# Attention on 8 cores: the running maximum is taken from PSUM, and the row of maxima stays there

### What does this kernel compute?

```python
q = (x @ wq + bq).reshape(b, n, REDUCED)       # n = 2048, REDUCED = 64
k = (x @ wk + bk).reshape(b, n, REDUCED)
v = (x @ wv + bv).reshape(b, n, w)
energy = jnp.einsum('bnr,bmr->bnm', q, k)
attn = jax.nn.softmax(energy, axis=-1)
out = jnp.einsum('bnm,bmd->bnd', attn, v).reshape(b, c, h, w)
out = out @ wo + bo
return out + x
```

### What does the change do?

- `top_scores` reads the new tile from its PSUM bank, no longer from the ring; the first maximum of a unit still takes the first tile from the ring. A score matmul with k of 3 or more now also waits for the maximum that read its bank, two tiles earlier.
- The row of maxima stays in PSUM: `less_max` reads it there, and the copy into SBUF (`keep_row`) is gone. For this the two banks `max_ps` and `sum_ps` alternate by unit, and `fold_sums` writes into the unit's own bank once the last `less_max` of the unit is done.
- GpSimd's sum of a tile waits for `prob_low` of that tile (`s_prob_lo`), not for the second exponential (`s_prob`).

```diff
+        row_ps = [max_ps, sum_ps]
...
-                pool.wait_ge(s_prob, n + 1)
+                pool.wait_ge(s_prob_lo, n + 1)
...
-                nc.vector.tensor_tensor(key_max[:, :], place(u, t), before, ALU.max).then_inc(s_key_max, 1)
+                nc.vector.tensor_tensor(key_max[:, :], s_ps[k % 2][:, :], before, ALU.max).then_inc(s_key_max, 1)
...
-                nc.vector.tensor_reduce(neg_f[:, :], max_ps[0:2 * BK, 0:P].rearrange("p (k i) -> p i k", i=BK), AX.X,
+                nc.vector.tensor_reduce(neg_f[:, :], row_ps[u % 2][0:2 * BK, 0:P].rearrange("p (k i) -> p i k", i=BK), AX.X,
...
-            def keep_row(u):
-                if u > 0:
-                    dve.wait_ge(s_less, tiles(u))
-                dve.wait_ge(s_row_ps, u + 1)
-                nc.vector.tensor_copy(neg_row[:, :], max_ps[:, :]).then_inc(s_row, 1)
...
-                dve.wait_ge(s_row, u + 1)
-                nc.vector.tensor_tensor(prob[i][:, :], place(u, n % NT), neg_row[:, :], ALU.add).then_inc(s_less, 1)
+                dve.wait_ge(s_row_ps, u + 1)
+                nc.vector.tensor_tensor(prob[i][:, :], row_ps[u % 2][:, :], place(u, n % NT), ALU.add).then_inc(s_less, 1)
...
                 if k >= 2:
                     pe.wait_ge(s_kept, tiles(u) + k - 1)
+                if k >= 3:
+                    pe.wait_ge(s_key_max, sums(u) + k - 2)
...
                 pe.wait_ge(s_sum_turn, (u + 1) * SUM_TURNS)
-                nc.tensor.matmul(sum_ps[:, 0:NB], fold, block_sum, start=True,
+                pe.wait_ge(s_less, tiles(u) + NT)
+                nc.tensor.matmul(row_ps[u % 2][:, 0:NB], fold, block_sum, start=True,
```

More of the change, by code:

```diff
@@ L220, in attention_block @@
         s_row_ps = sem("s_row_ps")
-        s_row = sem("s_row")
         s_less = sem("s_less")
@@ L594, in invert_sums @@
                     rows = slice(a * BK, (a + 1) * BK)
-                    cols = sum_ps[rows, 0:NB].rearrange("p (j a) -> p j a", j=TPU)[:, :, a]
+                    cols = row_ps[u % 2][rows, 0:NB].rearrange("p (j a) -> p j a", j=TPU)[:, :, a]
                     nc.vector.reciprocal(inv_sum[rows, :], cols).then_inc(s_inv, 1)
@@ L631, in _ @@
                 if t == NT - 1:
-                    keep_row(FIRST)
                     less_max(0)
@@ L683, in _ @@
                         block_max(u + 1)
-                    if m == ROW_AT:
-                        keep_row(u + 1)
         @block.tensor
@@ L746, in gather_max @@
                 pe.wait_ge(s_turn, turns(u) + 3)
-                nc.tensor.matmul(max_ps[0:2 * BK, 0:P], block_top[:, :, :].rearrange("p a f -> p (a f)"), ident[:, :],
+                nc.tensor.matmul(row_ps[u % 2][0:2 * BK, 0:P], block_top[:, :, :].rearrange("p a f -> p (a f)"), ident[:, :],
                                  start=True, stop=True).then_inc(s_max_ps, 1)
@@ L752, in spread_row @@
                 pe.wait_ge(s_turn, turns(u) + 7)
-                nc.tensor.matmul(max_ps[:, :], ones_r[0:2 * BK, :].to_broadcast([2 * BK, P]),
+                nc.tensor.matmul(row_ps[u % 2][:, :], ones_r[0:2 * BK, :].to_broadcast([2 * BK, P]),
                                  neg_spread.rearrange("p f i -> p (f i)"), start=True, stop=True).then_inc(s_row_ps, 1)
```

### What did one profiled run look like?

How to read it: one execution, slowest core, us unless ns; L and a number is a source line. 1 busy time by engine, 2 the same in 40 slices (tenths; PEclk the granted TensorE clock), 3 DMA queues, 4 the chain that set the end, 5 groups by cost and what they waited for, 6 DMA issues and landing times.

```text
span 315.9 us, 3775 instructions; the slowest of 8 cores (312.0 to 315.9 us)
## 1 busy us (share of the span) xinstructions
PE 292.2 (93%) x1313; PEld 236.0 (75%) x1313; DVE 266.5 (84%) x339; ACT 142.4 (45%) x263; POOL 132.8 (42%) x90
## 2 busy tenths in 40 slices
PE   7949999999999799689999987999999699999994
PEld 6738878888777577568887765888777478888873
DVE  2578657768979999996999999699999969999964
ACT  3444656566266445234544553354454223542520
POOL 0064000000018546543565653436676342878840
PEclk9987999999999999999999997999999799999998
DMA  7802932130000000000420000033000000200005
GB/s 163 226 11 81 280 147 70 46 111 2 0 0 0 2 0 0 1 2 0 174 93 2 0 0 1 0 135 133 0 2 0 1 1 33 102 0 2 0 0 133
DMA packets 5154, 15.44 MB, mean 49 GB/s; under 512 B 784, under 2 KB 1808, under 8 KB 4240
## 3 DMA queue, kind: packets, MB, share of 16 engines
q1 hardware_dynamic: 5136, 15.21, 15.5%
HBM read 11.01 MB, written 4.19 MB: 48 GB/s over the span
## 4 chain that ended last, share of the span: by engine, by line
DVE 37%; PE 25%; issue 16%; DMA 8%; POOL 5%; ACT 5%; SPq 2%; POOLq 1%; DVEq 1%; ACTq 0%
DVE key_max L522 12%; DVE prob_lo L570 8%; DMA xt_in<-in_xT_dram 5%; PE o_ps L766 4%; DVE xt_lo L570 4%; PE o_ps L767 4%; DVE prob L562 4%; POOL key_sum L356 3%; PE o_ps L772 3%; DMA bkq<-in_bkq_dram 3%; DVE xt_lo L492 2%; PE o_ps L691 2%; PE o_ps L692 2%; PE o_ps L693 2%; DVE xt_in L562 2%
## 5 line engine op out<-in xcount | busy, mean ns | idle before, releaser
L356 POOL TENSOR_TENSOR key_sum<-key_sum,prob 128x512 f32<-128x512 f32 x37 | 59.6, 1612 | 52.2 <-ACT prob L423 52.0
L766 PE MATMUL o_ps<-v_hi,prob_hi 128*128 128x512 f32 (+1 forms) x172 | 68.2, 396 | 0.0
L767 PE MATMUL o_ps<-v_lo,prob_hi 128*128 128x512 f32 (+1 forms) x172 | 66.6, 390 | 0.0
L422 ACT ACTIVATE prob_hi<-prob 128x512 fp32r<-128x512 f32 x43 | 27.2, 633 | 75.3 <-DVE prob L562 54.8
L522 DVE TENSOR_TENSOR key_max<-ring,key_max 128x512 f32<-128x512 f32 x56 | 56.9, 1015 | 2.2
L570 DVE TENSOR_TENSOR prob_lo<-prob,prob_hi 128x512 fp32r<-128x512 f32 x43 | 43.7, 1015 | 5.4 <-ACT prob L423 5.3
L772 PE MATMUL o_ps<-v_hi,prob_lo 128*128 128x512 f32 (+1 forms) x172 | 46.4, 383 | 0.0
L562 DVE TENSOR_TENSOR prob<-ring,neg_row 128x512 f32<-128x512 f32 x43 | 44.2, 1028 | 0.3
L356 POOL TENSOR_TENSOR key_sum<-key_sum,xt_in 128x512 f32<-128x512 f32 x19 | 31.3, 1650 | 27.6 <-ACT xt_in L423 27.5
L766 PEld LDWEIGHTS o_ps<-v_hi,prob_hi 128*128 128x128 f32 x172 | 33.3, 194 | 7.8 <-issue 1.2
L767 PEld LDWEIGHTS o_ps<-v_lo,prob_hi 128*128 128x128 f32 x172 | 33.2, 193 | 6.4
(11 more groups left out here) (133 smaller groups left out, 501.5 us busy)
## 6 DMA issues: line engine op xcount, KB each, us to landing
xt_in<-in_xT_dram SPq DMA_DIRECT2D x8, 512.0 KB, 4.1
xnat<-in_x_dram SPq DMA_DIRECT2D x4, 1024.0 KB, 7.2
out_dram<-xnat SPq DMA_DIRECT2D x3, 1024.0 KB, 4.3
ring<-in_wo_dram SPq DMA_DIRECT2D x4, 256.0 KB, 6.2
ring<-in_wvT_dram SPq DMA_DIRECT2D x3, 256.0 KB, 6.1
out_dram<-xnat SPq DMA_DIRECT2D x3, 256.0 KB, 3.2
ring<-in_wvT_dram SPq DMA_DIRECT2D x2, 128.0 KB, 3.3
prob<-in_wkq_dram SPq DMA_DIRECT2D x1, 256.0 KB, 8.8
```

The source lines that it names most:

```text
L356: nc.gpsimd.tensor_tensor(key_sum[:, :], before[:, :], prob[n % DEPTH][:, :], ALU.add).then_inc(s_key_sum, 1)
L422: nc.scalar.activation(prob_hi[i][:, :], prob[i][:, :], ACT.Exp).then_inc(s_prob_hi, 1)
L766: nc.tensor.matmul(ps[:, cols], hi, v_hi[:, m, cols], start=m == 0, stop=False)
L767: nc.tensor.matmul(ps[:, cols], hi, v_lo[:, m, cols], start=False, stop=False)
```

### How fast was the old version?

| | |
|---|---|
| median time of 3 runs | 317.82 us |
| span of the profiled execution (slowest core, core 6) | 315.9 us |
| spans of the 8 cores in it | 312.0 to 315.9 us |
| TensorE (PE) busy | 292.2 us, 93% |
| VectorE (DVE) busy | 266.5 us, 84% |
| GpSimd (POOL) busy | 132.8 us, 42% |
| ScalarE (ACT) busy | 142.4 us, 45% |

### Did it help?

The edit saved 1.5% of the run time.

The changed kernel takes 0.9845 of the time before, with a 95% interval of 0.9823 to 0.9868: 0.9845 x 318.05 us = 313.1 us, 4.9 us less.

What follows compares the result with a forecast made beforehand. Late VectorE holds up an otherwise full TensorE in units 0 to 2; afterwards TensorE sets the end. Waits 7.5 + 3.5 and clock 2 x 1.65 make 14.3 us, less 2 back: 317.8 - 12.3 = 305.5 us, 302.5 to 311 in 8 of 10.

Steps and rivals of the forecast that it cites:

- what comes back: Steps with two score tiles: next scores wait for VectorE; the row's spread may be reached before VectorE prepared it; 2 us.
- its delay at the tail: Last unit and tail: they stay, since a sum starting 0.7 us later also runs about 0.5 us shorter.
- The gain in the units: Units 0 to 2: 14.3 us of waits and clock go, 2 us come back, leaving 12.3 us.
- Waits and lowered clock of the kernel before: TensorE, units 0 to 2: gather waits 7.5 us, scores' bank waits 3.5, two clock dips of 1.65 each; 14.3 us.
- VectorE's relief: 60 maxima and 64 subtractions fall to about 0.68 us, some 42 us less, plus 2.7 us for four row copies.
- the 7.5 us of waits: Units 0 to 2: TensorE's gather of the maxima waits 7.5 us in three pieces because VectorE is late.
- The way to slower: Low parts meet GpSimd at 1.8 us, 52 score tiles each stop TensorE 0.4 us: 21 us back, 324 us; slower 0.04.

Runs made afterwards that it cites:

- both edits: Changed kernel, with each unit's first key sum waiting for the second exponential again and unit 0's maxima from the ring without the bank's wait: 0.9478, 301.4 us.

### Why was the prediction wrong?

The prediction gave 305.5 us, 302.5 to 311; the change takes 313.1 us. The side was right, faster, and 4.9 us came where 12.3 were forecast. By parts: the row of maxima in PSUM took off 12.9 us, the later sums 2.4 more, and the maxima from PSUM gave 10.4 back.

- **The main cause of the gain.** The row of maxima stays in PSUM and the subtraction reads it there, so a subtraction takes 0.68 us where it took 1.03 on average beside GpSimd's sums. With this part alone the kernel took 305.2 us (318.05 us before). With the row in PSUM, and GpSimd's sums waiting for the low part as well, it took 302.75 us; these later sums alone gave 316.0 us. The copies of the row, which go with this part, were not timed apart from it.
- **The main cause of the missing gain.** Taking the running maxima from PSUM cost 10.4 us: with the maxima back on the ring in SBUF, no score matmul waiting for them, and all else as changed, 302.75 us stood against 313.1 us. A score bank, which ScalarE's copy alone held before, is now held until VectorE has read it too. The maximum still waits for that copy, so nothing is gained in delay, and TensorE waited 11.4 us in ten pieces for the maxima, where none was before.
- **The step that failed: what comes back, put at 2 us.** The sum of the prediction took 2 us for scores that wait for VectorE and for the spread of the row. It looked for the bank's wait only in the units' steps with two score tiles. It left out the projections, where unit 0's scores are made between the products for K, Q and V. There VectorE has low parts ahead of the maxima, GpSimd does nothing, and a maximum from SBUF takes 0.69 us as from PSUM. This stretch, from the first low part of V to the first spread of the row, went from 56.75 to 63.45 us; with unit 0's maxima alone back on the ring it was 56.75 us again and the kernel took 306.5 us.
- **The second part of that step: the later sum.** The prediction counted its delay at the tail alone. At the start of a unit the sum of tiles 0 and 1 now waits for a low part that stands behind other work in VectorE's order (the epilogue, in unit 0 the last low part of V), the subtraction for tile 3 waits for this sum, and a maximum and a score matmul wait behind it: 2.62, 1.89 and 1.90 us in three units. With this one sum set back to the second exponential the units fell from 208.7 to 204.2 us and the kernel took 307.3 us. With both edits it took 301.4 us: 11.7 us had come back by these two ways, where the prediction had 2, and 2.6 us of waits for maxima were still left.
- **The gain in the units was forecast at 12.3 us and measured at 12.35 (221.05 to 208.7 us), by luck.** Waits and lowered clock of the kernel before were put at 14.3 us; with the first sum set back the units lost 221.05 - 204.2 = 16.85 us, with 2.6 us of new waits still in them. So about 19.4 us could be had there, and what came back was 4.5 + 2.6 = 7.1 us in place of 2. The two misses cancelled.
- **VectorE's relief was right in kind and not the measure.** Maxima and subtractions did fall to 0.68 us each; VectorE's busy time fell by 60 us, more than the 45 forecast, as the low parts got shorter too (1.015 to 0.785 us). But VectorE was late by 2.5 us at each gather, and the row in PSUM with the later sums left only 2.2 us of the 7.5 us of waits there, with all maxima on the ring. What the maxima from PSUM add, once most of their waits are mended, is not resolved: 301.4 us against 302.75 us, with intervals that overlap.
- **The way to slower named the right wait, but not its cause.** It let each of the 52 newly bound score tiles stop TensorE for 0.4 us, if low parts still met GpSimd at 1.8 us. Low parts fell to 0.785 us, and still ten of the 52 tiles stopped TensorE, at 1.1 us on average, because of what stands ahead of the maximum in VectorE's order.

### What carries over to other kernels?

An operation that reads a PSUM bank directly can save a contended read, but it also becomes a second reader that holds the bank; before moving it, look in every stage for what stands ahead of the new reader in its engine's order, above all in the stages where the old read cost nothing. When an engine is late by a few us at a rendezvous, move first the operations that can leave its contended path without a new wait on another engine, time that alone, and stop when the rendezvous hardly waits. When a wait is moved to a later event, follow it through the buffers that it frees, at the first steps of each unit too, where other work stands in between.

### What did the runs show of the hardware?

An operation of VectorE on 128x512 float32 with both inputs in SBUF and an operation of GpSimd that reads SBUF ran one after the other: with all maxima from the ring, two maxima and two GpSimd operations took 4.0 us together (108.56 to 112.56), where alone they take 2 x 0.68 + 2 x 1.29 = 3.94 us. So 0.68 us became 1.79 us for a maximum in the kernel before, and 1.29 us became 1.74 to 1.81 us on GpSimd. With one input in PSUM both kept their times: in the kernel before, the epilogue's four operations, which read PSUM, took 0.68 us each beside a sum of 1.29 us. The Trainium skill, "SBUF — State Buffer", section "Who interferes with whom", says that the port pair which the two engines share is an exclusive lock, that a VectorE instruction with two SBUF inputs contends for it with a GpSimd instruction that reads SBUF, and that one with at most one SBUF input, outside the modes that use two ports, does not. The traces agree in both directions, by the numbers just given.

Not expected was that much of this cost moves rather than goes. When the kernel before was changed only so that GpSimd's sums wait for the low part of their own tile, the maxima became shorter (1015 to 928 ns), two of three subtractions too (1028 to 961 ns), the low parts hardly (1015 to 1009 ns), and the subtractions into the third buffer longer (1061 to 1205 ns): VectorE's busy time fell by 6.8 us. When instead the row stayed in PSUM and the subtractions no longer read SBUF twice, it fell by 28 us, though the maxima grew to 1050 ns.
